# The weighed list rows of an edge layer split in two parts and added by rounded products of 256 columns, with a new order of stages

### What is the reference?

```python
hi = jnp.einsum('bsh,hk->bsk', x, W1[:H])
hj = jnp.einsum('bsh,hk->bsk', x, W1[H:])
h = jax.nn.relu(hi[:, :, None, :] + hj[:, None, :, :] + b1)
y = jnp.einsum('bijk,kl->bijl', h, W2) + b2
y = _layernorm(y, gamma, beta)
out = jnp.einsum('bij,bijh->bih', adj, y)
...
x = _layernorm(x + out, axis=-1)
```

### What does the change do?

The weighed list rows yC are turned into yS, which holds beside each tile of 128 columns its values in the rounded format f32r (written by ScalarE, `round_rows`) and what is left of the f32 value (written by GpSimd, `round_rest`). The scatter multiplies ST, now also in f32r, by both parts in one product of 256 columns. `total` adds the two halves of the result one after the other. yC becomes one buffer in place of two, and `weigh_csr` waits for the unit before to have been split. T3, START3 and CATCH are new, so all edge stages have a new order. Some tiles used only at the start or in the fallback for crowded lists share memory with others (left out here).

```diff
-        ST = [sb(f"ST{q}", [P, GROUP * CSR, P]) for q in K2]
+        ST = [sb(f"ST{q}", [P, GROUP * CSR, P], f32r) for q in K2]
+        edge_i = hC[:, 0:CH].bitcast(i32)
...
-        yC = [sb(f"yC{q}", [P, GROUP * CSR, P]) for q in K2]
+        yC = [sb("yC", [P, GROUP * CSR, P])] * 2
+        yS = [sb(f"yS{q}", [P, GROUP * CSR, 2, P], f32r) for q in K2]
...
-        O_ps = results(bank[6])
+        O_ps = bank[6][:, :].rearrange("p (g s f) -> p g s f", g=GROUP, s=2)
...
-        T3 = {"idx": 0, "T": 2.44, "spu": 3.82, "hs": 6.51, "beg": 7.08, "Qp": 7.27, "rows": 8.02, "spl": 8.21, "kS": 11.23, "V": 11.89,
-              "g0": 12.34, "T2": 14.04, "r0": 14.78, "cols": 15.16, "gc": 15.34, "kST": 15.55, "g1": 15.81, "rc": 16.63, "r1": 17.9,
-              "m0": 18.3, "mc": 19.24, "s0": 19.26, "m1": 19.31, "sqc": 20.27, "d0": 20.97, "s1": 21.21, "dc": 21.5, "d1": 23.51,
-              "std": 23.58, "rec": 24.31, "w": 25.33, "x0": 25.58, "yn": 25.84, "x1": 25.92, "a1": 28.54, "a2": 29.78, "sc": 31.11,
-              "tot": 33.56, "gm": 33.91, "rs": 34.76, "st": 35.78, "ag": 37.68, "fstd": 38.76, "frec": 41.49, "om": 43.47, "sh": 46.57,
-              "app": 49.01}
+        T3 = {"idx": 0, "beg": 0.03, "spu": 3.72, "T": 4.88, "Qp": 6.49, "rows": 10.02, "kS": 11.17, "V": 11.23, "hs": 11.31, "spl": 11.86,
+              "T2": 13.73, "cols": 14.77, "g0": 16.29, "kST": 16.35, "r0": 17.22, "gc": 18.6, "g1": 18.92, "rc": 20.02, "mc": 20.15,
+              "r1": 21.03, "m1": 21.24, "sqc": 22.25, "s1": 22.44, "m0": 22.99, "s0": 23.17, "dc": 23.84, "d1": 24.23, "d0": 24.39,
+              "std": 25.36, "rec": 25.75, "w": 27.02, "yn": 27.94, "x1": 28.39, "x0": 28.95, "yh": 30.03, "yl": 32, "sc": 32.59,
+              "a1": 32.78, "a2": 33.22, "tot": 35.83, "gm": 37.94, "rs": 41.57, "st": 46.64, "ag": 48.72, "om": 49.41, "fstd": 50.09,
+              "frec": 50.13, "sh": 53.17, "app": 54.96}
-        START3, EARLY, CATCH, COUNTED = 216.0, 5.0, 25.0, 217.0
+        START3, EARLY, CATCH, COUNTED = 226.0, 5.0, 40.0, 217.0
         def flow(stages, p, counts, ages):
...
                 wait_past(pool, b["HE1_psum"], count(2))
+            def round_rest(q, u, count):
+
+                pool.wait_ge(b["yC_ready"], count())
+                pool.wait_ge(b["yS_upper"], count())
+                wait_past(pool, b["O_psum"], count(2))
+                nc.gpsimd.tensor_tensor(yS[q][:, :, 1, :], yC[q][:, :, :], yS[q][:, :, 0, :].bitcast(f32), ALU.subtract).then_inc(b["yS_ready"], 1)
+
             def add_halves(q, u, count):
                 pool.wait_ge(b["ymE0_ready"], count())
...
                 wait_past(act, b["erstd_ready"], count(2))
+            def round_rows(q, u, count):
+                act.wait_ge(b["yC_ready"], count())
+                wait_past(act, b["O_psum"], count(2))
+                nc.scalar.activation(yS[q][:, :, 0, :], yC[q][:, :, :], ACT.Copy).then_inc(b["yS_upper"], 1)
+
             def out_std(q, u, count):
                 act.wait_ge(b["omv_ready"], count())
                 wait_past(act, b["orstd_done"], count(2))
...
             def weigh_csr(q, u, count):
                 dve.wait_ge(b["wE_ready"], count())
-                wait_past(dve, b["O_psum"], count(2))
+                wait_past(dve, b["yS_ready"], count(1))
             def total(q, u, count):
                 dve.wait_ge(b["O_psum"], count())
                 dve.wait_ge(b["accE_ready"], count())
                 wait_past(dve, b["tout_ready"], count(2))
-                nc.vector.tensor_tensor(tot[q][:, :, :], O_ps, accE[q][:, :, :], ALU.add).then_inc(b["tot_ready"], 1)
+                nc.vector.tensor_tensor(tot[q][:, :, :], O_ps[:, :, 0, :], accE[q][:, :, :], ALU.add).then_inc(b["tot_upper"], 1)
+                dve.wait_ge(b["tot_upper"], count())
+                nc.vector.tensor_tensor(tot[q][:, :, :], O_ps[:, :, 1, :], tot[q][:, :, :], ALU.add).then_inc(b["tot_ready"], 1)
             def out_stats(q, u, count):
                 dve.wait_ge(b["tout_ready"], count())
...
                     pe.wait_ge(s["hh_ready"], GROUPS)
-                pe.wait_ge(b["yC_ready"], count())
+                pe.wait_ge(b["yS_ready"], count())
                 pe.wait_ge(b["ST_ready"], count())
                 wait_past(pe, b["tot_ready"], count(1))
                 for g in K2:
                     for c in range(CSR):
-                        last = nc.tensor.matmul(O_ps[:, g, :], ST[q][:, g * CSR + c, :], yC[q][:, g * CSR + c, :], start=c == 0, stop=c == CSR - 1)
+                        last = nc.tensor.matmul(O_ps[:, g, :, :], ST[q][:, g * CSR + c, :], yS[q][:, g * CSR + c, :, :], start=c == 0, stop=c == CSR - 1)
                 last.then_inc(b["O_psum"], 1)
...
-            edge_stages = [(T3["spl"], split_lower), (T3["hs"], add_ends), (T3["a1"], add_halves), (T3["a2"], add_pairs), (T3["gm"], times_gamma),
+            edge_stages = [(T3["spl"], split_lower), (T3["hs"], add_ends), (T3["yl"], round_rest), (T3["a1"], add_halves), (T3["a2"], add_pairs), (T3["gm"], times_gamma),
...
-                      (T3["sqc"], square_csr), (T3["std"], spread), (T3["fstd"], out_std), (T3["app"], apply_out)]
+                      (T3["sqc"], square_csr), (T3["std"], spread), (T3["yh"], round_rows), (T3["fstd"], out_std), (T3["app"], apply_out)]
```

More of the change, by code:

```diff
@@ L79, in gnn_stack @@
         tq = sb("tq", [P, P], bf16)
-        edge_i = sb("edge_i", [P, CH], i32)
         edge = sb("edge", [P, CH])
-        edge1 = sb("edge1", [P, CH])
         edge7 = sb("edge7", [P, CSR_W])
@@ L98, in gnn_stack @@
         b2c = sb("b2c", [P, P])
-        split = [sb(f"split{n}", [P, P]) for n in range(4)]
+        split = [sb(f"split{n}", [P, P]) for n in range(2)]
         part = [sb(f"part{n}", [P, P], bf16) for n in range(9)]
@@ L187, in gnn_stack @@
         y4 = [sb(f"y4{q}", [P, GROUP, P]) for q in K2]
-        aATs = sb("aATs", [P, 3, P], bf16)
-        aT16 = sb("aT16", [P, CH], bf16)
         invp = 1.0 / P
@@ L246, in gnn_stack @@
         aS, aT, abegun = run(S[0][:, :, :])[:, 0:CH], run(T[0][:, :, :])[:, 0:CH], run(begun[0][:, :, :])[:, 0:CH]
+        aT16, aATs = run(begun[1][:, :, :])[:, 0:CH], [gOT[0][:, 0, :], gOT[0][:, 1, :], gOT[1][:, 0, :]]
+        edge1 = hE[1][:, 0:CH]
         aHu, aHl, apos = gHu[0][:, 0, :], gHl[0][:, 0, :], Qp[0][:, 0, :]
-        aST, asq = ST[0][:, 0:TILES, :], sqE[0][:, 0:TILES, :]
+        aST, asq = sqE[1][:, 0:TILES, :], sqE[0][:, 0:TILES, :]
         aWS, ayn, ahT = ym[0][:, 0, 0:TILES, :], yC[0][:, 0:TILES, :], hE[0][:, 0:CH]
@@ L296, in gnn_stack @@
                   "YE0_psum", "YE1_psum", "YC_psum", "sqE0_ready", "sqE1_ready", "sqC_ready", "ssE0_ready", "ssE1_ready", "ssC_ready",
-                  "esd_ready", "erstd_ready", "wE_ready", "ymE0_ready", "ymE1_ready", "yC_ready", "O_psum", "half_done", "accE_ready",
+                  "esd_ready", "erstd_ready", "wE_ready", "ymE0_ready", "ymE1_ready", "yC_ready", "yS_upper", "yS_ready", "O_psum", "tot_upper", "half_done", "accE_ready",
                   "tot_ready", "gout_done", "tout_ready", "ostats_done", "omv_ready", "omean_ready", "ostd_ready", "orstd_done", "oshift_ready", "out_ready"]
@@ L711, in graph @@
                     nc.gpsimd.tensor_tensor(aHl, gH[0][:, h, :], aHu.bitcast(f32), ALU.subtract).then_inc(a["split_done"], 1)
-                    nc.gpsimd.tensor_tensor(aATs[:, 0, :], aAT[:, :], zeros[:, :], ALU.add).then_inc(a["at_high"], 1)
+                    nc.gpsimd.tensor_tensor(aATs[0], aAT[:, :], zeros[:, :], ALU.add).then_inc(a["at_high"], 1)
                     after(pool, "at_high", g + 1)
-                    nc.gpsimd.tensor_tensor(rest[:, :], aAT[:, :], aATs[:, 0, :], ALU.subtract).then_inc(a["at_rest"], 1)
+                    nc.gpsimd.tensor_tensor(rest[:, :], aAT[:, :], aATs[0], ALU.subtract).then_inc(a["at_rest"], 1)
                     after(pool, "at_rest", g + 1)
-                    nc.gpsimd.tensor_tensor(aATs[:, 1, :], rest[:, :], zeros[:, :], ALU.add).then_inc(a["at_middle"], 1)
+                    nc.gpsimd.tensor_tensor(aATs[1], rest[:, :], zeros[:, :], ALU.add).then_inc(a["at_middle"], 1)
                     after(pool, "at_middle", g + 1)
-                    nc.gpsimd.tensor_tensor(aATs[:, 2, :], rest[:, :], aATs[:, 1, :], ALU.subtract).then_inc(a["at_split"], 1)
+                    nc.gpsimd.tensor_tensor(aATs[2], rest[:, :], aATs[1], ALU.subtract).then_inc(a["at_split"], 1)
                     after(pool, "O_ready", g + 1)
@@ L940, in layer3_constants @@
                 then(nc.vector.tensor_copy(edge[:, :], edge_i[:, :]))
-                nc.vector.tensor_scalar(edge1[:, :], edge[:, :], 1.0, None, ALU.add)
                 nc.vector.tensor_scalar(edge7[:, :], edge[:, 0:CSR_W], 2.0, 2.0 * ELL - 1.0, ALU.mult, ALU.add)
@@ L1163, in _ @@
             with dve.If(fullest > CAPACITY):
+                nc.vector.tensor_scalar(edge1[:, :], edge[:, :], 1.0, None, ALU.add)
                 def mark(n):
@@ L1454, in graph @@
```

(2 more changed lines are left out.)

### What did one profiled run look like?

The page is one execution under the profiler, slowest core; times in us unless marked ns, Lnnn a source line. Parts: engine busy times, 40 slices in busy tenths (PEclk is TensorE's granted clock), DMA queues, the critical chain, the costliest instruction groups (busy, mean ns, idle before and its releaser), DMA issues. The chain is left out here.

```text
span 468.9 us, 14160 instructions
## 1 busy us (share of the span) xinstructions
PE 438.1 (93%) x3427; PEld 414.8 (88%) x3427; DVE 416.4 (89%) x1522; ACT 386.6 (82%) x994; POOL 358.2 (76%) x669
## 2 busy tenths in 40 slices
PE   2869999999999999889999999999999999999980
PEld 1769999999999999779999999999999999999980
DVE  4999999999999999967988988898889888989873
ACT  1238999999999999977889888888888888888872
POOL 5248999999999899845776867686768676868655
PEclk9989999999999999999999999999999999999996
DMA  6023344444454843134231313131313131313111
GB/s 216 10 69 106 117 148 141 155 147 148 158 159 158 255 156 115 68 87 146 84 93 53 103 52 99 53 98 51 100 53 99 51 100 52 99 51 97 33 36 48
DMA packets 50651, 47.60 MB, mean 102 GB/s; under 512 B 5424, under 2 KB 42288, under 8 KB 50608
## 3 DMA queue, kind: packets, MB, share of 16 engines
q1 hardware_dynamic: 50608, 47.12, 32.5%
HBM read 28.22 MB, written 18.87 MB: 100 GB/s over the span
## 5 line engine op out<-in xcount | busy, mean ns | idle before, releaser
L1383 PEld LDWEIGHTS bank<-w2c,hE 128*128 128x128 f32 x512 | 67.3, 192 | 2.3
L1383 PE MATMUL bank<-w2c,hE 128*128 128x128 f32 x512 | 67.5, 275 | 0.0
L823 ACT ACTIVATE hE<-bank,const 128x512 f32<-128x512 f32 x64 | 44.1, 690 | 8.6 <-PE bank L1364 8.4
L1099 DVE TENSOR_REDUCE ssum<-sqE 128x4 f32<-128x512 f32 x64 | 43.4, 678 | 7.6 <-ACT sqE L835 6.5
L835 ACT ACTIVATE sqE<-bank 128x512 f32<-128x512 f32 x64 | 38.3, 598 | 13.4 <-PE bank L1383 13.3
L968 DVE BATCH_NORM_STATS2 stats<-t 128x6 f32<-128x128 f32 x192 | 44.6, 273 | 1.5 <-issue 1.3
L1116 DVE TENSOR_TENSOR ym<-bank,wE 128x512 f32<-128x512 f32 x64 | 43.7, 683 | 1.7 <-POOL wE L682 0.4
L657 POOL TENSOR_TENSOR half<-ym 128x512 f32<-128x512 f32 x32 | 40.7, 1273 | 3.1 <-DVE ym L1116 2.6
L644 POOL TENSOR_TENSOR gHl<-gH,gHu 128x512 fp32r<-128x512 f32 x32 | 41.1, 1285 | 1.2 <-issue 1.2
L1381 PE MATMUL bank<-bias,ones_b 128*128 128x512 bf16 x96 | 36.5, 380 | 0.0
L1413 PE MATMUL bank<-yC,ST 128*128 128x128 f32 x256 | 33.9, 275 | 2.8 <-DVE yC L1122 2.8
(11 more groups left out here) (178 smaller groups left out, 1662.8 us busy)
## 6 DMA issues: line engine op xcount, KB each, us to landing
hh_scratch<-hh SPq DMA_DIRECT2D x32, 256.0 KB, 2.2
gH<-hh_scratch SPq DMA_DIRECT2D x32, 256.0 KB, 2.8
A<-adj_groups SPq DMA_DIRECT2D x32, 128.0 KB, 2.1
X<-x_groups SPq DMA_DIRECT2D x32, 128.0 KB, 2.2
AT<-adjT_groups SPq DMA_DIRECT2D x32, 128.0 KB, 2.2
res_scratch<-res SPq DMA_DIRECT2D x32, 128.0 KB, 2.0
gRES<-res_scratch SPq DMA_DIRECT2D x32, 128.0 KB, 2.5
out<-y SPq DMA_DIRECT2D x32, 128.0 KB, 1.9
```

The source lines that it names most:

```text
L823: nc.scalar.activation(hE[g][:, :], HE_ps, ACT.Relu, bias=C["L3_b1"]).then_inc(b[f"hE{g}_ready"], 1)
L1099: nc.vector.tensor_reduce(ssum[q][:, g * ELL:(g + 1) * ELL], sqE[g][:, :, :], AX.X, ALU.add).then_inc(b[f"ssE{g}_ready"], 1)
L1383: last = nc.tensor.matmul(ps[:, i, :], hidden[:, i * P:(i + 1) * P], w2c[:, :], start=False, stop=i == tiles - 1)
```

### How long did it take before?

| | us |
|---|---|
| time, median of 3 runs (470.16 to 471.15) | 471.09 |
| the profiled execution: its time | 470.59 |
| its span | 468.9 |
| PE busy in the span | 438.1 |
| PEld busy | 414.8 |
| DVE busy | 416.4 |
| ACT busy | 386.6 |
| POOL busy | 358.2 |

### What happened to the run time?

The kernel now needs 0.96% more time.

The changed kernel takes 475.78 us (median of 4 runs, 475.01 to 476.31) against 471.12 us before: a ratio of 1.0096, with a 95% interval of 1.007 to 1.0122. It is slower by 4.7 us. Its profiled execution has a span of 474.4 us, against 468.9 us.

The account below looks back on a forecast made before the run. TensorE was taken to set the edge phase's pace, the bound moving to ScalarE after the change. 471.1 us less 5.5 for shorter units, plus 1 at the end and 1 at the passage, gave 467.6; predicted 467.3, range 459 to 474 us.

Parts of the forecast that it names:

- the passage to the edge phase: Edge stages stand some 10 us later in the order beside the last dense stages; priced at 1 us.
- The gain of TensorE: Scatter: eight f32 records, 0.89 us, become four rounded products, some 0.47 us; TensorE falls by 0.42 us a unit.
- The price of the split: Each unit, ScalarE gains a copy like 622 ns, GpSimd a subtraction like 1284 ns, VectorE a second total of 412 ns.
- The new distance of units: Edge phase: bound moves to ScalarE, 7.42 us; 7.57 us a unit likeliest, 0.19 less over 29 units, 5.5 us.
- The end: Last unit's weighed rows pass ScalarE and GpSimd before the scatter, plus a second total: about 1 us.
- The sum: Whole kernel: 471.1 - 5.5 + 2 = 467.6 us, while 467.3 us was predicted.
- The way to the other side: Longer chain and single weighed-rows buffer eat the 0.19 us, later start idles TensorE some 4 us: 475 us; slower 0.28.

### Why was the prediction wrong?

It forecast 467.3 us, faster, in a range of 459 to 474; the kernel took 475.78 us and was slower.

**The main cause: the passage to the edge phase.** The prediction saw that the edge stages stand some 10 us later in the order beside the last dense stages, and priced that at 1 us. This is the step that failed. From the products that count the edges to the first unit's total it is 33.68 us after the change and 27.44 before, 6.24 us more, and 5.64 of them lie ahead of the first weighing of list rows, where the split has no work yet. 3.74 us come from one slot of VectorE's queue: the new order puts the stage that makes begun (the marks from which the list's S and ST are formed) ahead of the inverse deviations and so, in the passage, the second unit's begun ahead of the last dense group's variance. That begun took 1.78 us beside a GpSimd operation; ScalarE waited 1.72 us for the variance and TensorE 2.05 us for what ScalarE had queued behind it, and TensorE's clock stood at 1.2 GHz for the first gathers. With that one number of the order changed, and all else as in the change, the way from the count to the first total took 29.94 us, and the same again in a kernel that also left out three quarters of the rests; the kernel took 470.99 us (0.9991 to 1.002 of before), 4.8 us less than the change, of which 1.0 us lies between the first and the last total. That the slot costs this is shown by the run; how the 3.74 us divide into waiting and the lower clock is read from the traces.

The other 2.5 us are two things. From the first weighing to the first total the kernel with begun moved takes 7.12 us in place of 6.32: 0.80 us for the split's own chain, as with the split in the old order (7.09). The other 1.7 us lie ahead of the weighing and remain from the late place and the new order; no run parts them.

The prediction took the late place as a danger and mis-sized it, without the wait and the clock. In the kernel before, with nothing changed but the two numbers that place the first units, a late place made 4.7 us, and the time 477.22 us; there too a begun of 1.91 us beside a GpSimd operation stood ahead of a dense variance, TensorE waited 2.07 us for it, and the clock fell to 1.2 GHz. But in the changed kernel those two numbers, set back (with begun of the first unit held behind the count of the edges), returned 2.15 us only.

**The gain of TensorE, nearly right.** It was to lose 0.42 us of work a unit, by a scatter (the products with ST) of rounded 256-column products; measured from start to start, the scatter went from 0.89 to 0.56 us, a gain of 0.33.

**The price of the split, right.** It put a copy on ScalarE at 622 ns, a subtraction on GpSimd at 1284 and a second total on VectorE at 412; they took 619, 1276 and 425 ns.

**The new distance of units, mis-sized.** The step said that the bound moves to ScalarE and that a unit takes 7.57 us in place of 7.76, 5.5 us less over the run. Read from the totals, a unit took 7.82 us before and takes 7.73 (15.45 for two), and from the first to the last weighing 2.53 us are won. The step added up busy times by engine and took the fullest, with an allowance for gaps. With the second total left out, VectorE had one operation of 0.43 us a unit less, and two units still took 15.44 us; a part of it came back as longer begun, and VectorE's busy time fell by 1.03 us in 50. With three quarters of GpSimd's subtraction left out (and begun moved as above), they took 15.39 in place of 15.38. So relieving either of the two alone gave nothing; both at once were not tried, nor GpSimd with begun in its place of the change. What is left as likely is the ring from the products of y through squares, sums, root, inverse and weights to the weighing that empties the bank for the next products, in which ScalarE's queue has a part; this is read from the timeline and was not shown by a run of its own.

**The end, nearly right.** 1 us was put down for the last unit's way through the split and its second total. From its weighing to its total it is 4.88 us in place of 3.58, 1.30 more, and from there to the end of the span 7.62 in place of 7.59.

**The sum.** The three terms, -5.5 and twice 1, give 467.6 us, while 467.3 was forecast; this changes nothing. Measured, the distance of units gave 2.5 us in place of 5.5, the end took 1.3 in place of 1, and the passage up to the first weighing 5.6 in place of 1.

**The way to the other side** named gaps from the longer chain and from the single buffer of the weighed rows, and TensorE idle for some 4 us at the start, ending at 475 us; slower had a chance of 0.28. The time is close to what happened, and the idle start is part of it. The reasons fit only in part: about half of the gain stayed, and the stretch that holds the split's chain cost 0.6 us at the start. The single buffer shows no gap in the steady part: the subtraction that reads it ends at 305.40 us, and the next weighing starts at 309.49. That a slot of VectorE's queue would hold up the last dense work was not in it.

### What carries over to other kernels?

Where in-order queues pass from one phase to the next, a new order is to be read there stage by stage, not only in the steady loop: look at what each moved stage now stands ahead of, and whether something that it waits or is held for can hold up the last work of the old phase. Where the engines are all nearly full, adding up busy times doesn't give the new bound: busy time can itself be waiting, and relieving one engine alone may give nothing back, as two runs here showed. Measuring from a common mark to the first unit, from unit to unit, and from the last unit to the end parts such a change into terms that can each be tested by a run. The marks have to stand ahead of the changed work: the total, which stands behind the split, hid its 1.30 us in the last unit, and the weighing showed it.

### What did the runs show of the hardware?

VectorE's begun (128x256, f32 to bf16, both in SBUF, two operations a unit) takes 513 ns an operation in the changed kernel and 352 ns with the stage moved behind the inverse deviations, 407 ns before. It is long where a GpSimd operation runs beside it. Without the second total the two took 1.36 us beside the last slot sums and the residual, ending 0.16 us after the latter. With the split in the old order they took 2.08 us beside the 1.35 us subtraction of the lower parts, ending 0.15 us after it; there the mean was 1034 ns an operation, and VectorE showed 49.61 of 50 us busy. In the changed kernel the longer begun is 0.2 us a unit that the prediction's sum for VectorE lacked. The Trainium skill, in SBUF — State Buffer, section Who interferes with whom, says that VectorE and GpSimd share one pair of ports, that an instruction such as tensor_scalar in a two-port mode can take it, and that whoever comes second waits for the whole instruction of the other; the trace agrees, by the ends just named.

TensorE's granted clock fell to 0.50, 1.2 GHz, in the passage of the changed kernel at the end of TensorE's wait of 2.05 us for S (it was 0.73 from 208.0 to 208.5 us, and 0.50 from there to 215.0); one and the same stretch of products then took 2.74 us in place of 1.52. In the kernel without the second total it fell at the end of a wait of 2.28 us for S. In the kernel with begun moved, where that wait was 0.96 us, the clock stayed at 1.00 there. A wait of 2 us on TensorE thus cost more than 2 us.
